# Reordering the pieces of a software-pipelined cross-attention iteration on TensorE, VectorE and ScalarE

## The chip, the cores and the metric

The kernel runs on one core of a Trainium2 chip (trn2). The metric is the device time of one execution in microseconds, the median over several executions. TensorE, VectorE (DVE in the profile), ScalarE (ACT), GpSimd (POOL) and SyncE (SP) each run their own list of instructions in the order written and meet only through semaphores.

## The reference

Two transformer-like layers over `x` of 32 x 64 tokens of 256 channels, with a context of 32 x 256 positions of 128 channels. Six stages each add to `x`: cross attention with 16 heads, causal self attention, a quantised gated FFN, cross attention with one wide head, causal self attention, and a mixture of 32 experts with top 8. The change touches the first stage alone:

```python
Q = (x @ Wq.T).reshape(B, xN, NUM_HEADS, HEAD_DIM)      # x is layer-normalised, 16 heads of 16
KV = (z @ Wkv.T).reshape(B, zN, 2, NUM_HEADS, HEAD_DIM) # z is the context
attn = jnp.einsum('bqhd,bkhd->bhqk', Q, K) * SCALE
attn = jax.nn.softmax(attn, axis=-1)
O = jnp.einsum('bhqk,bkhd->bqhd', attn, V).reshape(B, xN, DIM)
return O @ Wo.T
```

## The kernel before

The first stage is `cross_heads`. The 2048 tokens form 16 tiles of 128 tokens, two sequences each; one iteration `i` of the stage is one tile. An iteration has eight score groups `k` (0 to 7), each of two heads for both sequences: 128 rows (two heads by 64 queries) by 2 x 256 keys, one PSUM bank of 512 columns.

The pieces on TensorE, with the line under which the profile shows them:

- `scores(i, u, half)` (L383): 16 matmuls that fill banks 0 to 3 with four score groups. It waits until the four exps that read these banks before are done.
- `turn(i, k)` (L395): four 128x128 transposes of the exponentials of group k into bank 4 (`TB`). There is one such bank, so it waits for exps k and for the copy of the transposes before it.
- `mix(i, u, g)` (L410): 32 small matmuls, probabilities by V, for the groups 2g and 2g+1, into bank 5. It waits for the copy `turned(i, 2g+1)`.
- `mixed` (L419): four transposes of the head outputs of a tile. `tail2` (L230) and `tail3` (L474): transpose of the normalised output and the projection with Wo.
- `normed` (L230), `qproj` (L435), `kproj` (L448 to L450) and `vproj` (L459 to L461) for the tile `i + 1`: transposes of the normalised x, and the projections. `kproj` and `vproj` come twice in an iteration and share bank 6.

On VectorE: `rowmax(i, k)` (L536) takes the negated maximum of a score bank, `turned(i, k)` (L542) copies the transposes of bank 4 into `PT`, `denominators` (L549) and `normalise` (L554) follow `mixed`, `add_x` (L559) adds to X, `ln_dve` and `ln_dve2` do the layer norm of a tile two ahead. On ScalarE: `exps(i, k)` (L633, two instructions), `k_out` (L645), `v_out` (L655), `q_out` (L640), `o_out` (L662), `ot_out` (L667) and `ln_act` (L241) take results out of PSUM, `cx_high` (L650) rounds the context. GpSimd spreads the queries (`spread`, L742), takes the low half of the context and, late in the pipeline, quantises weights for the third stage. One score group so passes scores, rowmax, exps, turn, turned, mix.

A function `body(i, u, front, mid, tail, late, ld)` on each engine writes out the order of its pieces for one iteration by hand: `front` pieces belong to tile i + 1, `mid` pieces to tile i, `tail` pieces to tile i - 1. `long_pipeline` calls it for i = -1, 0, 1, then `once` (the sums of weights for the quantisation), then a hardware loop over i = 2 to 13, then i = 14, 15 and 16. In the order before, `scores(i + 1, v, 0)` stands last in the body of tile i, and `mix(i, 2)`, `turn(i, 7)` and `mix(i, 3)` stand in the body of tile i + 1.

Of the kernel before, what the change touches and what calls it, by code (L numbers as in the profile page):

```python
# [52 lines left out]
def opening(i):  # L53

    return isinstance(i, int) and i == -1
# [229 lines left out]
def cross_heads(nc, ctx, env):  # L285
# [52 lines left out]
    with nc.Block() as block:  # L338
# [32 lines left out]
        def _(eng):  # L371
# [18 lines left out]
            def turn(i, k):  # L390
                eng.wait_ge(c_exp, NS * i + k + 1)
                reach(eng, c_te, NS * i + k)
                for b in range(2):
                    for kt in range(2):
                        ins = eng.transpose(ps[:, TB, (2 * b + kt) * P:(2 * b + kt + 1) * P],  # L395
                                            Pr[:, k % NP, b, kt * P:(kt + 1) * P], ident[:, :])
                ins.then_inc(c_t, 1)
# [79 lines left out]

            def body(i, u, front, mid, tail, late, ld):
                v = 1 - u
                if tail:  # L480
                    mix(i - 1, v, 2)
                    turn(i - 1, 7)
                if front:
                    normed(i + 1, v)
                    kproj(i + 1, v, 0)
                if mid:
                    turn(i, 0)
                if tail:
                    mix(i - 1, v, 3)
                if front:  # L490
                    vproj(i + 1, v, 0)
                if mid:
                    turn(i, 1)
                if tail:
                    mixed(i - 1)
                if front:
                    qproj(i + 1, v)
                if mid:
                    turn(i, 2)
                    scores(i, u, 1)  # L500
                    turn(i, 3)
                    mix(i, u, 0)
                if front:
                    vproj(i + 1, v, 1)
                if mid:
                    turn(i, 4)
                    mix(i, u, 1)
                if tail:
                    tail2(i - 1, v)
                if mid:  # L510
                    turn(i, 5)
                if front:
                    kproj(i + 1, v, 1)
                if tail:
                    tail3(i - 1, v)
                if mid:
                    turn(i, 6)
                if front:
                    scores(i + 1, v, 0)

            def weight_sums():

# [7 lines left out]
        @block.vector  # L530
        def _(eng):
            g["give"](eng, "vector")

            def rowmax(i, k):
                eng.wait_ge(c_s, NS * i + k + 1)
                eng.tensor_reduce(mx[:, k % NP, :], ps[:, k % NP, :].rearrange("p (a n) -> p a n", a=2),  # L536
                                  AX.X, ALU.max, negate=True).then_inc(c_max, 1)

            def turned(i, k):
                eng.wait_ge(c_t, NS * i + k + 1)  # L540
                reach(eng, c_pv, NG * i + k // 2 - 1)
                eng.tensor_copy(PT[:, k % 4, :, :, :], ps[:, TB, :]).then_inc(c_te, 1)  # L542

            O = ps[:, OB, 0:HEADS * OW].rearrange("p (n c) -> p n c", c=OW)

            def denominators(t):
                eng.wait_ge(c_ot, t + 1)
                reach(eng, c_on, t)
                eng.reciprocal(rden[:, :].unsqueeze(2), O[:, :, HD:HD + 1]).then_inc(c_rd, 1)  # L549

            def normalise(t, u):
                eng.wait_ge(c_rd, t + 1)
                reach(eng, c_t2, t - 1)
                eng.tensor_tensor(On[:, u, :].rearrange("p (n d) -> p n d", d=HD), O[:, :, 0:HD],  # L554
                                  rden[:, :].unsqueeze(2).to_broadcast([P, HEADS, HD]), ALU.mult).then_inc(c_on, 1)

            def add_x(t):
                eng.wait_ge(c_wo, t + 1)
                eng.tensor_tensor(X[:, t, :], ps[:, FB, 0:DIM], X[:, t, :], ALU.add).then_inc(s_xdone, 1)  # L559

            def body(i, u, front, mid, tail, late, ld):
                v = 1 - u
                if opening(i):
                    ln_dve(eng, 0, 0, 0)
                    ln_dve2(eng, 0, 0, 0)
                if tail:
                    turned(i - 1, 6)
                if mid:
                    rowmax(i, 0)
                    rowmax(i, 1)  # L570
                    rowmax(i, 2)
                if tail:
                    turned(i - 1, 7)
                if mid:
                    rowmax(i, 3)
                    turned(i, 0)
                if further(i):
                    ln_dve(eng, 0, i + 2, u)
                elif closing(i):
                    ln_dve(eng, 1, 0, v)  # L580
                if mid:
                    turned(i, 1)
                if tail:
                    denominators(i - 1)
                    normalise(i - 1, v)
                if mid:
                    turned(i, 2)
                    rowmax(i, 4)
                    turned(i, 3)
                    rowmax(i, 5)  # L590
                    rowmax(i, 6)
                    turned(i, 4)
                    rowmax(i, 7)
                    turned(i, 5)
                if further(i):
                    ln_dve2(eng, 0, i + 2, u)
                elif closing(i):
                    ln_dve2(eng, 1, 0, v)
                if tail:
                    add_x(i - 1)  # L600

            def weight_scales():

                eng.wait_ge(q_sum, 1)
                eng.tensor_scalar(wsc[:, :], ps[:, FB, 0:3], 1.0 / (DIM * INNER), 1e-5, ALU.mult,
                                  ALU.max).then_inc(q_sc, 1)
                eng.wait_ge(q_sc, 1)
                eng.reciprocal(wrs[:, :], wsc[:, :]).then_inc(q_rs, 1)
                Vs = g["Vs"]
                eng.memset(Vs[:, :, :, :, :].rearrange("p u n b c -> p (u n b c)"), 0.0).then_inc(s_half, 1)  # L610
                eng.wait_ge(s_half, 3)
                for e in range(2):
                    eng.memset(Vs[SEQ * e:SEQ * (e + 1), :, :, :, 2 * HD + e].rearrange("p u n b -> p (u n b)"),
                               1.0).then_inc(s_half, 1)

            eng.memset(g["mhalf"][:, :], -0.5).then_inc(s_half, 1)
            eng.memset(g["epsc"][:, :], EPS).then_inc(s_half, 1)
            long_pipeline(eng, body, weight_scales)

            eng.wait_ge(s_w1, 16 * len(g["late_loads"]))  # L620
            for n in (2, 5):
                eng.tensor_scalar(g["bqs"][n][:, :], g["bqk"][n][:, 0:2], SCALE, None, ALU.mult)
            eng.tensor_copy(g["identb"][:, :], ident[:, :])

        @block.scalar
        def _(eng):
# [50 lines left out]
            def body(i, u, front, mid, tail, late, ld):  # L677
                v = 1 - u
                if opening(i):
                    cx_high(0, 0, 1)  # L680
                if mid:
                    exps(i, 0)
                    exps(i, 1)
                if front:
                    ln_act(eng, 0, i + 1, v, FB)
                    k_out(i + 1, v, 0)
                if tail:
                    o_out(i - 1)
                if mid:
                    exps(i, 2)  # L690
                if front:
                    v_out(i + 1, v, 0)
                if tail and known(i, 2):
                    weight_part(0)
                if mid:
                    exps(i, 3)
                if front:
                    q_out(i + 1, v)
                if further(i):
                    cx_high(i + 2, u, ld if u else ld + 1)  # L700
                if tail and known(i, 2):
                    weight_part(1)
                if mid:
                    exps(i, 4)
                    exps(i, 5)
                if front:
                    v_out(i + 1, v, 1)
                if tail:
                    ot_out(i - 1, v)
                if mid:  # L710
                    exps(i, 6)
                if tail and known(i, 2):
                    weight_part(2)
                if mid:
                    exps(i, 7)
                if front:
                    k_out(i + 1, v, 1)
# [1502 lines left out]
```

## Time and profile before

| | |
|---|---|
| time of three executions | 1338.34, 1343.69, 1344.62 us, median 1343.69 |
| the profiled execution | 1338.34 us, span of its profile 1336.5 us |
| first stage in the profile | `scores(0, 0)` starts at 18.44 us, the last `add_x` at 274.17 us |
| busy share of the span | TensorE 91%, VectorE 60%, ScalarE 49%, GpSimd 42% |
| granted TensorE clock, mean | 0.965 of full speed |

Times are microseconds from the start of the span. A row of the timeline gives start, duration, engine, line, operation, output and inputs, and how many instructions are merged in it. Square brackets give the idle time of the engine before it and what ended that idle time. A matmul's duration includes the time for its results to drain, so the next one starts before it ends; what a piece costs TensorE is the distance from its start to the start of the next piece that didn't wait.

### The profile page before, as it was taken

The numbers are of one execution on the slowest core, as the hardware profiler recorded it, in microseconds if no ns is written. First come the engines' busy times: TensorE is split into PE (matmuls) and PEld (weight loads), VectorE is DVE, ScalarE is ACT, GpSimd is POOL, SyncE is SP. The second block draws the span as 40 slices with busy tenths as digits, with TensorE's granted clock in tenths as the row PEclk, the third lists the DMA queues.
The fourth block names the chain that finished last, engine by engine and source line by source line (L and its number), as shares of the span: only waits on it lengthen the run. The fifth ranks groups of instructions, "written<-read, shape, count | busy, mean of one in ns | idle before, by whom it ended". The sixth has DMA issues, their size and how long they took to land. (4 is left out here: it accounts for less than half of the span.)

```text
span 1336.5 us, 30356 instructions
## 1 busy us (share of the span) xinstructions
PE 1212.8 (91%) x9776; PEld 950.0 (71%) x9776; DVE 807.1 (60%) x1822; ACT 654.0 (49%) x1374; POOL 556.2 (42%) x794
## 2 busy tenths in 40 slices
PE   6899999879996767998886899999999999999998
PEld 4677777657773435876664578888888788888886
DVE  3688888757775993548887764444444444444443
ACT  4766666534544984444443533433334344443332
POOL 3244444457773331437775433333333233333332
PEclk9999999989997996899998999999999999999999
DMA  7200000000000001200000033333333333333331
GB/s 252 79 18 16 16 16 8 2 1 1 0 0 1 0 0 40 64 25 1 0 0 25 27 119 117 111 110 110 110 110 110 119 120 114 111 110 111 110 110 58
DMA packets 34041, 81.88 MB, mean 61 GB/s; under 512 B 4356, under 2 KB 11524, under 8 KB 33992
## 3 DMA queue, kind: packets, MB, share of 16 engines
q1 hardware_dynamic: 32952, 80.21, 18.6%
q10 hardware_dynamic: 1040, 1.05, 0.2%
q8 instruction: 27, 0.44, 0.1%
q14 instruction: 22, 0.18, 0.0%
HBM read 78.87 MB, written 2.38 MB: 61 GB/s over the span
## 5 line engine op out<-in xcount | busy, mean ns | idle before, releaser
L2156 POOL TENSOR_TENSOR sw<-sg,wb 128x512 f32<-128x512 f32 x136 | 176.7, 1299 | 397.6 <-ACT sg L2055 382.6
L2110 DVE TENSOR_TENSOR a<-sw,ps 128x512 f32<-128x512 f32 x136 | 93.5, 687 | 234.8 <-POOL sw L2156 234.8
L2060 ACT ACTIVATE ah<-a 128x512 fp32r<-128x512 f32 x136 | 85.9, 632 | 285.9 <-DVE a L2110 277.0
L1983 PE MATMUL ps<-Hh,wh 128*128 128x512 f32 x544 | 215.8, 397 | 3.2 <-DVE wl L2096 2.7
L1985 PE MATMUL ps<-Hh,wl 128*128 128x512 f32 x544 | 213.8, 393 | 0.0
L1984 PE MATMUL ps<-Hl,wh 128*128 128x512 f32 x544 | 213.1, 392 | 0.0
L633 ACT ACTIVATE Pr<-ps,mx 128x256 f32<-128x256 f32 x256 | 104.1, 480 | 62.2 <-DVE mx L536 62.2
L2114 DVE TENSOR_TENSOR al<-a,ah 128x512 fp32r<-128x512 f32 x136 | 94.2, 692 | 62.0 <-ACT ah L2060 58.5
L1983 PEld LDWEIGHTS ps<-Hh,wh 128*128 128x128 f32 x544 | 102.4, 188 | 26.1 <-issue 4.4
L1985 PEld LDWEIGHTS ps<-Hh,wl 128*128 128x128 f32 x544 | 102.7, 189 | 24.2
L1984 PEld LDWEIGHTS ps<-Hl,wh 128*128 128x128 f32 x544 | 102.5, 189 | 22.8
L1996 PE MATMUL ps<-ah,wh 128*128 128x512 f32 x272 | 108.2, 398 | 0.3
L1998 PE MATMUL ps<-ah,wl 128*128 128x512 f32 x272 | 107.4, 395 | 0.0
L1997 PE MATMUL ps<-al,wh 128*128 128x512 f32 x272 | 106.0, 390 | 0.0
L542 DVE COPY PT<-ps 128x512 f32<-128x512 f32 x128 | 88.2, 689 | 28.8 <-PE ps L395 26.5
L2055 ACT ACTIVATE sg<-ps 128x512 f32<-128x512 f32 x136 | 81.3, 598 | 47.2 <-PE ps L1985 47.2
L395 PE MATMUL ps<-ident,Pr 128*128 128x128 f32 x512 | 80.6, 280 | 12.9 <-DVE PT L542 11.8
L536 DVE TENSOR_REDUCE mx<-ps 128x2 f32<-128x512 f32 x128 | 83.3, 683 | 10.9 <-PE ps L383 10.8
L1112 POOL TENSOR_TENSOR Sm<-Sm,mx 128x512 f32<-128x512 f32 x64 | 66.9, 1045 | 50.1 <-DVE mx L965 49.5
L1119 POOL TENSOR_TENSOR Kbd<-KT,mask 128x256 f32<-128x256 f32 x128 | 79.7, 644 | 17.6 <-ACT KT L1068 14.9
L395 PEld LDWEIGHTS ps<-ident,Pr 128*128 128x128 f32 x512 | 57.6, 142 | 32.1 <-ACT Pr L633 17.9
L1057 ACT ACTIVATE Pr<-Sm 128x512 f32<-128x512 f32 x64 | 40.3, 630 | 72.9 <-POOL Sm L1112 72.9
(233 smaller groups left out, 2456.2 us busy)
## 6 DMA issues: line engine op xcount, KB each, us to landing
wb<-token_weights SPq DMA_DIRECT2D x66, 512.0 KB, 3.6
raw<-in_ew SPq DMA_DIRECT2D x68, 384.0 KB, 3.1
cx<-in_ctxT SPq DMA_DIRECT2D x16, 256.0 KB, 2.8
cT<-in_ctxT SPq DMA_DIRECT2D x16, 256.0 KB, 2.7
X<-in_x SPq DMA_DIRECT2D x1, 1536.0 KB, 7.3
wqkv<-in_wqkv SPq DMA_DIRECT2D x2, 768.0 KB, 5.5
raw3g<-in_wg SPq DMA_DIRECT2D x1, 1024.0 KB, 5.1
raw3u<-in_wu SPq DMA_DIRECT2D x1, 1024.0 KB, 7.2
```

Source lines behind the costliest of these rows:

```text
L395: ins = eng.transpose(ps[:, TB, (2 * b + kt) * P:(2 * b + kt + 1) * P], Pr[:, k % NP, b, kt * P:(kt + 1) * P], ident[:, :])
L542: eng.tensor_copy(PT[:, k % 4, :, :, :], ps[:, TB, :]).then_inc(c_te, 1)
L633: ins = eng.activation(Pr[:, k % NP, b, :], ps[:, k % NP, b * CTX:(b + 1) * CTX], ACT.Exp, bias=mx[:, k % NP, b:b + 1])
L1983: eng.matmul(ps[:, bank, :], wh[:, u, w], HhT[:, c, cols], start=(c == 0), stop=False)
L1984: eng.matmul(ps[:, bank, :], wh[:, u, w], HlT[:, c, cols], start=False, stop=False)
L1985: ins = eng.matmul(ps[:, bank, :], wl[:, u, w], HhT[:, c, cols], start=False, stop=(c == 1))
L1996: eng.matmul(bank, wh[:, u, w], ah[:, tt, :], start=first, stop=False)
L1997: eng.matmul(bank, wh[:, u, w], al[:, tt, :], start=False, stop=False)
L1998: ins = eng.matmul(bank, wl[:, u, w], ah[:, tt, :], start=False, stop=last)
L2110: eng.tensor_tensor(a[:, tt, :], sw[:, tt, :], ps[:, UB[tt], :], ALU.mult).then_inc(m_a, 1)
L2114: eng.tensor_tensor(al[:, tt, :], a[:, tt, :], ah[:, tt, :].bitcast(F32), ALU.subtract).then_inc(m_al, 1)
L2156: eng.tensor_tensor(sw[:, tt, :], sg[:, tt, :], wb[:, u, tt * UT:(tt + 1) * UT], ALU.mult).then_inc(m_sw, 1)
```

## The change

Only the order of calls in three `body` functions of `cross_heads` changes. No instruction is added or removed, and waits, tiles and banks stay.

- TensorE: `scores(i, u, 0)` moves from the end of the body before to the head of its own body. `mix(i, 2)` and `turn(i, 7)` move from the head of the next body to the end of their own, so that `turn(i, 7)` comes right before `scores(i + 1, 0)`. `kproj(0)` comes before `normed`; `turn(i, 1)` after `mixed`; `mix(i, 0)` and `vproj(1)` before `turn(i, 3)` and `scores(i, 1)`; `mix(i, 1)` and `tail2` before `turn(i, 4)`; `tail3` before `turn(i, 5)` and `kproj(1)` after it.
- VectorE: `turned(i - 1, 7)` comes ahead of the four rowmax, `turned(i, 0)` ahead of `rowmax(i, 3)`; `denominators` and `normalise` move ahead of `turned(i, 1)`, `ln_dve` behind `turned(i, 2)`, `rowmax(i, 4)` behind `turned(i, 3)`, `turned(i, 6)` to the end of its own body.
- ScalarE: `k_out(0)` and `o_out` come between `exps(i, 0)` and `exps(i, 1)`, `ln_act` after `exps(i, 1)`, `v_out(1)` ahead of `exps(i, 4)`, `ot_out` between `exps(i, 4)` and `exps(i, 5)`.

```diff
@@ -477,46 +477,46 @@
 
             def body(i, u, front, mid, tail, late, ld):
                 v = 1 - u
-                if tail:
-                    mix(i - 1, v, 2)
-                    turn(i - 1, 7)
-                if front:
-                    normed(i + 1, v)
-                    kproj(i + 1, v, 0)
-                if mid:
-                    turn(i, 0)
+                if mid:
+                    scores(i, u, 0)
                 if tail:
                     mix(i - 1, v, 3)
                 if front:
+                    kproj(i + 1, v, 0)
+                    normed(i + 1, v)
+                if mid:
+                    turn(i, 0)
+                if front:
                     vproj(i + 1, v, 0)
-                if mid:
-                    turn(i, 1)
                 if tail:
                     mixed(i - 1)
+                if mid:
+                    turn(i, 1)
                 if front:
                     qproj(i + 1, v)
                 if mid:
                     turn(i, 2)
+                    mix(i, u, 0)
+                if front:
+                    vproj(i + 1, v, 1)
+                if mid:
+                    turn(i, 3)
                     scores(i, u, 1)
-                    turn(i, 3)
-                    mix(i, u, 0)
-                if front:
-                    vproj(i + 1, v, 1)
-                if mid:
-                    turn(i, 4)
                     mix(i, u, 1)
                 if tail:
                     tail2(i - 1, v)
                 if mid:
-                    turn(i, 5)
-                if front:
-                    kproj(i + 1, v, 1)
+                    turn(i, 4)
                 if tail:
                     tail3(i - 1, v)
                 if mid:
+                    turn(i, 5)
+                if front:
+                    kproj(i + 1, v, 1)
+                if mid:
                     turn(i, 6)
-                if front:
-                    scores(i + 1, v, 0)
+                    mix(i, u, 2)
+                    turn(i, 7)
 
             def weight_sums():
 
@@ -564,29 +564,26 @@
                     ln_dve(eng, 0, 0, 0)
                     ln_dve2(eng, 0, 0, 0)
                 if tail:
-                    turned(i - 1, 6)
+                    turned(i - 1, 7)
                 if mid:
                     rowmax(i, 0)
                     rowmax(i, 1)
                     rowmax(i, 2)
+                    turned(i, 0)
+                    rowmax(i, 3)
                 if tail:
-                    turned(i - 1, 7)
-                if mid:
-                    rowmax(i, 3)
-                    turned(i, 0)
+                    denominators(i - 1)
+                    normalise(i - 1, v)
+                if mid:
+                    turned(i, 1)
+                    turned(i, 2)
                 if further(i):
                     ln_dve(eng, 0, i + 2, u)
                 elif closing(i):
                     ln_dve(eng, 1, 0, v)
                 if mid:
-                    turned(i, 1)
-                if tail:
-                    denominators(i - 1)
-                    normalise(i - 1, v)
-                if mid:
-                    turned(i, 2)
+                    turned(i, 3)
                     rowmax(i, 4)
-                    turned(i, 3)
                     rowmax(i, 5)
                     rowmax(i, 6)
                     turned(i, 4)
@@ -596,6 +593,8 @@
                     ln_dve2(eng, 0, i + 2, u)
                 elif closing(i):
                     ln_dve2(eng, 1, 0, v)
+                if mid:
+                    turned(i, 6)
                 if tail:
                     add_x(i - 1)
 
@@ -680,12 +679,14 @@
                     cx_high(0, 0, 1)
                 if mid:
                     exps(i, 0)
-                    exps(i, 1)
-                if front:
-                    ln_act(eng, 0, i + 1, v, FB)
+                if front:
                     k_out(i + 1, v, 0)
                 if tail:
                     o_out(i - 1)
+                if mid:
+                    exps(i, 1)
+                if front:
+                    ln_act(eng, 0, i + 1, v, FB)
                 if mid:
                     exps(i, 2)
                 if front:
@@ -700,14 +701,14 @@
                     cx_high(i + 2, u, ld if u else ld + 1)
                 if tail and known(i, 2):
                     weight_part(1)
+                if front:
+                    v_out(i + 1, v, 1)
                 if mid:
                     exps(i, 4)
-                    exps(i, 5)
-                if front:
-                    v_out(i + 1, v, 1)
                 if tail:
                     ot_out(i - 1, v)
                 if mid:
+                    exps(i, 5)
                     exps(i, 6)
                 if tail and known(i, 2):
                     weight_part(2)
```

## Rows read from the trace of the kernel before

**Rows 1.** Busy time by window: us, busy us per engine, clock, DMA share, GB/s.

```profile
50.00:60.00 10.00, 7.20 (x103) 5.88 (x104) 6.35 (x14) 4.29 (x11) 0.00 (x0) 0.83 0.01 2
160.62:175.84 15.22, 14.66 (x231) 11.81 (x230) 12.37 (x23) 10.28 (x25) 6.88 (x13) 1.00 0.06 17
252.00:270.00 18.00, 13.52 (x274) 9.73 (x274) 13.49 (x24) 7.75 (x19) 10.84 (x23) 1.00 0.01 2
```

**Rows 2.** Timeline of TensorE over one iteration of the loop.

```profile
158.46 0.47 PE L448 MATMUL ps<-cxh,wkvh 128*128 128x512 f32 x1
...
159.23 1.02 PE L474 MATMUL ps<-wo,OnT 128*128 128x256 f32 x4
...
160.09 0.60 PE L395 MATMUL ps<-ident,Pr 128*128 128x128 f32 x4
...
160.62 1.15 PE L383 MATMUL ps<-KT,Qbd 32*128 32x256 f32 x16
...
164.41 0.63 PE L395 MATMUL ps<-ident,Pr 128*128 128x128 f32 x4 [0.55 <-DVE PT L542]
...
164.97 0.65 PE L410 MATMUL ps<-PT,V 128*32 128x64 f32 x32
...
165.56 0.39 PE L459 MATMUL ps<-wkvh,cxh 128*128 128x256 f32 x1
...
166.38 0.60 PE L395 MATMUL ps<-ident,Pr 128*128 128x128 f32 x4
...
166.81 0.60 PE L419 MATMUL ps<-ident,OS 128*128 128x128 f32 x4
...
167.25 1.06 PE L435 MATMUL ps<-hT,wq 128*128 128x128 f32 x8
...
168.14 0.60 PE L395 MATMUL ps<-ident,Pr 128*128 128x128 f32 x4
...
168.67 1.15 PE L383 MATMUL ps<-KT,Qbd 32*128 32x256 f32 x16
...
169.75 0.66 PE L395 MATMUL ps<-ident,Pr 128*128 128x128 f32 x4
...
175.85 0.50 PE L383 MATMUL ps<-KT,Qbd 32*128 32x256 f32 x4
```

**Rows 3.** Timeline of VectorE and ScalarE behind the `scores` of 160.62.

```profile
161.78 1.89 DVE L536 TENSOR_REDUCE mx<-ps 128x2 f32<-128x512 f32 x3 [0.28 <-PE ps L383]
...
162.59 1.57 ACT L633 ACTIVATE Pr<-ps,mx 128x256 f32<-128x256 f32 x4 [2.16 <-DVE mx L536]
...
163.59 0.68 DVE L542 COPY PT<-ps 128x512 f32<-128x512 f32 x1
```

**Rows 4.** Timeline of iteration 0: `k_out` and the `vproj` behind it.

```profile
22.04 0.62 ACT L645 ACTIVATE KT<-ps 128x512 f32<-128x512 f32 x1
...
22.72 0.39 PE L459 MATMUL ps<-wkvh,cxh 128*128 128x256 f32 x1 [0.83 <-ACT KT L645]
```

**Rows 5.** Timeline of iteration 15, which has no front pieces, and the tail.

```profile
251.83 1.15 PE L383 MATMUL ps<-KT,Qbd 32*128 32x256 f32 x16
...
257.13 0.63 PE L395 MATMUL ps<-ident,Pr 128*128 128x128 f32 x4 [0.29 <-DVE PT L542]
...
258.63 0.63 PE L395 MATMUL ps<-ident,Pr 128*128 128x128 f32 x4 [0.42 <-DVE PT L542]
...
259.19 1.15 PE L383 MATMUL ps<-KT,Qbd 32*128 32x256 f32 x16
...
261.97 0.66 PE L395 MATMUL ps<-ident,Pr 128*128 128x128 f32 x4 [0.47 <-ACT Pr L633]
...
269.41 0.68 PE L419 MATMUL ps<-ident,OS 128*128 128x128 f32 x4 [0.72 <-ACT OS L662]
270.12 0.26 DVE L549 RECIPROCAL rden<-ps 128x16 f32<-128x16 f32 x1 [2.14 <-PE ps L419]
270.41 0.42 DVE L554 TENSOR_TENSOR On<-ps,rden 128x256 f32<-128x256 f32 x1
```

More of the change, by code:

```diff
@@ L490, in body @@
                 if front:
+                    kproj(i + 1, v, 0)
[3 more added lines that the diff above has]
+                if front:
                     vproj(i + 1, v, 0)
+                if tail:
+                    mixed(i - 1)
                 if mid:
                     turn(i, 1)
-                if tail:
-                    mixed(i - 1)
                 if front:
@@ L499, in body @@
                     turn(i, 2)
-                    scores(i, u, 1)
-                    turn(i, 3)
                     mix(i, u, 0)
@@ L505, in body @@
                 if mid:
-                    turn(i, 4)
+                    turn(i, 3)
+                    scores(i, u, 1)
                     mix(i, u, 1)
@@ L510, in body @@
                 if mid:
+                    turn(i, 4)
+                if tail:
+                    tail3(i - 1, v)
+                if mid:
                     turn(i, 5)
@@ L513, in body @@
                     kproj(i + 1, v, 1)
-                if tail:
-                    tail3(i - 1, v)
                 if mid:
                     turn(i, 6)
-                if front:
-                    scores(i + 1, v, 0)
+                    mix(i, u, 2)
+                    turn(i, 7)
             def weight_sums():
@@ L581, in body @@
                 if mid:
-                    turned(i, 1)
-                if tail:
-                    denominators(i - 1)
-                    normalise(i - 1, v)
-                if mid:
-                    turned(i, 2)
+                    turned(i, 3)
                     rowmax(i, 4)
-                    turned(i, 3)
                     rowmax(i, 5)
@@ L682, in body @@
                     exps(i, 0)
+                if front:
+                    k_out(i + 1, v, 0)
+                if tail:
+                    o_out(i - 1)
+                if mid:
                     exps(i, 1)
@@ L685, in body @@
                     ln_act(eng, 0, i + 1, v, FB)
-                    k_out(i + 1, v, 0)
-                if tail:
-                    o_out(i - 1)
                 if mid:
```

## The prediction

> **What bounds the kernel now.** The change stays inside the first stage, so I read the busy time by window first, for one loop iteration of that stage. In 15.22 us TensorE is busy 14.66, VectorE 12.37, ScalarE 10.28 and GpSimd 6.88 [rows 1]: TensorE sets the pace, and only its waits can be won back. The timeline of TensorE over the same iteration shows where the waits are. One stands out: 0.55 us before `turn(i, 0)` at 164.41, ended by VectorE's copy L542 [rows 2]. The timeline of VectorE and ScalarE says why. `scores(i, 0)` starts at 160.62; VectorE takes three rowmax from 161.78 and only then `turned(i - 1, 7)` at 163.59, which frees bank 4; TensorE goes on 0.82 after that copy started [rows 2, 3]. So in the order before 3.79 us pass from the scores to `turn(i, 0)`.
>
> **What TensorE's pieces cost when nothing waits**, from start to start [rows 2]: scores 1.08 (168.67 to 169.75), turn 0.53 (168.14 to 168.67), mix 0.59, vproj 0.82, mixed 0.44, qproj 0.89, kproj 0.77 (158.46 to 159.23), tail3 0.86. The whole iteration without its wait is 15.2 - 0.55 = about 14.65. The change alters no piece, so 14.65 is the floor of the new order too. It could win 0.55 us an iteration at most; the question is what it then waits for.
>
> **Three latencies** decide that, and the trace of before shows each of them uncovered.
> - Scores to the first turn of that half (rowmax, two exps, turn): 2.78. It is seen in iteration 15, scores at 259.19 and `turn(15, 4)` at 261.97, which waited 0.47 for ScalarE's exp [rows 5]. Iteration 15 has no `vproj(1)` there; in the loop its 0.82 of work covered that wait. I use 2.79.
> - Turn to next turn through the single bank 4 (transposes, copy, transposes): 1.50. It is seen from 257.13 to 258.63, with 0.42 of wait for L542 though `mixed` stood between [rows 5].
> - Copy start to the turn or mix that it releases: 0.82 (163.59 to 164.41) [rows 2, 3].
>
> **The change part by part.** I replay the new TensorE order, t = 0 at `scores(i, 0)`.
>
> *Head of the iteration.* `turned(i - 1, 7)` now runs while TensorE is still in the scores, before the first rowmax, so the 0.55 goes. In its place `turn(i, 0)` waits for the exps: work ahead of it is scores 1.08, mix 0.59, kproj 0.77 and `normed`, two transposes, about half of mixed, 0.22, together 2.66; the chain gives 2.79. Wait 0.13.
>
> *Middle.* `k_out(0)` now stands right behind `exps(i, 0)`, whose result is there at 2.67 (2.79 less 0.12 of signalling). `vproj(0)` followed `k_out`'s start by 0.68 [rows 4]: 2.72 + 0.68 = 3.40, wait 0.08. `mixed` follows at 4.22, turn 1 at 4.66. `denominators` now comes before `turned(i, 1)`: reciprocal 0.71 after mixed, normalise 0.29 later [rows 5], so 5.22, and with most of its 0.42 the copy starts at 5.56, though the transposes were ready about 5.34. It frees bank 4 for turn 2 at 5.56 + 0.82 = 6.38, where the work (turn 0.53, qproj 0.89) ended at 6.08. Wait 0.30. Then turn, mix, vproj, turn, 0.53 + 0.59 + 0.82 + 0.53, puts `scores(i, 1)` at 8.85. Of ScalarE's work ahead of exps 3 the ends lie before 7, so `turn(i, 3)` doesn't wait.
>
> *Second half of the scores.* This is the large term. Before, `turn(i, 3)`, `mix(i, 0)` and `vproj(1)` stood between `scores(i, 1)` and `turn(i, 4)`: 1.98 on top of the 1.08 of scores, more than the 2.79 of the chain. All three now stand ahead of the scores. Left behind are `mix(i, 1)` 0.59 and `tail2`, two transposes, about 0.3. So TensorE reaches `turn(i, 4)` at 8.85 + 1.97 and goes on at 8.85 + 2.79 = 11.64. Wait 0.82. VectorE and ScalarE are free at that time (the copy of turn 3 starts at 9.0), so the chain is neither longer nor shorter than in rows 5. Behind the waiting turn stand `tail3`, `kproj(1)` and everything else of TensorE.
>
> *End.* Turns 4, 5, 6 and 7 follow with tail3 (0.53 + 0.86 = 1.39), kproj (1.30) and a mix (1.12) between them, each less than the 1.50 of the loop over bank 4. Waits 0.11, 0.20, 0.38: `turn(i, 7)` is at 11.64 + 4.50 = 16.14 and the next `scores(i + 1, 0)` at 16.67. Before, `scores(i + 1, 0)` stood between turn 6 and turn 7 and covered that loop.
>
> *Sum for one iteration*: waits 0.13 + 0.08 + 0.30 + 0.82 + 0.11 + 0.20 + 0.38 = 2.02 in place of 0.55; 16.67 in place of 15.2: +1.45.
>
> *VectorE, ScalarE and GpSimd.* The other moves cost nothing by themselves: an iteration has 16.67 - 12.4 = 4.3 us of room on VectorE and 6.4 on ScalarE, and the pieces named above are the ones that TensorE meets late. If that cover were gone, each would cost its own duration, 0.4 to 0.7. The context loads keep SP's order and depend on GpSimd's low halves, which have 9 us of room an iteration. Nothing on GpSimd is waited for sooner than before: the scores that need the spread queries now come 1.1 us later.
>
> *How often.* Iterations 3 to 14 are twelve regular ones (six of them from 160.62 to 251.83 take 15.2 each [rows 2, 5]): 12 x 1.45 = 17.4. Iterations 0, 1, 2 and 15 lack pieces or hold the weight sums; some of their waits lie beside ones that they have already. I count them between nothing and 1.45 and take 0.6 each, an estimate: +2.5. Sum: +20. The sum stands on the profiled execution, 1338.3 + 20 = 1358. That was the lowest of three and the median is 5.4 higher; I see no reason that the new kernel's median should lie on the lowest, so 1343.7 + 20 = **1363.5 us**.
>
> *Bounds.* Low: were the middle waits (0.08 and 0.30) nothing and the four odd iterations free, +1.07 x 12 = 13. High: if ScalarE's pieces in the middle also hold turn 1 and turn 3, by one `o_out` or v_out of about 0.4 more, 1.9 x 16 = 30.
>
> **TensorE's clock.** The new iteration is idle in short pieces, 2.0 of 16.7 us. The nearest stretch is iteration 15 and the tail, 252 to 270, busy 13.52 of 18 us, and the clock stayed at 1.00 (2.4 GHz) there; between 50 and 60, busy 7.20 of 10, it was granted 0.83, part of the time at 1.2 GHz [rows 1]. At 88% busy the new iteration lies on the side of the first. I take no cost from the clock.
>
> The Trainium skill, "TensorE: Matmul & The Clock Gate", section "Why this matters for your kernels", advises against idle gaps of TensorE between bursts of matmuls, since they bring it back to its half rate. By that rule the added waits could cost more than their own length; by the row of 252 to 270, with more idle time, they don't. The rule speaks for the rival "clock" below.
>
> **The rivals.**
> - *Main case*, the replay: 1363.5, own range 1355 to 1371. Chance 0.82.
> - *The loop over bank 4 hides* (milder): the waits at the end vanish since VectorE is less loaded there, 0.69 less an iteration, +0.76 x 12 = 9, about 1353. Against it: the 1.50 was measured with VectorE free [rows 5]. Chance 0.05.
> - *Clock*: it falls as it did from 50 to 60. A mean of 0.83 is a third of the time at half speed. The part of the new iteration that TensorE itself paces is 16.67 - 2 x 2.79 - 4.5 = 6.6 us; a third of it doubled is 2.2 an iteration, x 16 = 35 more: about 1398. Chance 0.04.
> - *No change*: the waits of 2.02 are half covered, as the odd iterations and the prologue gain what the loop loses (`kproj` before `normed` there). Between 1337 and 1350.4. Chance 0.05.
> - *Faster*, one mechanism: the half of the scores before `turn(i, 4)`. If rowmax could start on a bank as soon as its own two matmuls are done, well before the 16th, the chain of 2.79 would shrink to the 1.97 of work beside it; it decides below 1.97. With the loop over bank 4 also covered the 0.55 is won and 16 x 0.55 = 8.8 gives 1335. Against it: in rows 3 the first rowmax started 1.16 after the scores, with 0.28 of VectorE waiting for nothing else. Chance 0.04.
>
> **How the numbers follow.** A difference of 0.5% (6.7 us) is about what a measurement of this kernel can tell from none. Faster by more is the last rival, 0.04; within it is "no change", 0.05, and a little of the milder case, 0.06 in all; slower 0.90. The range goes from 1353 (+9 on the median) to 1373 (+30): it takes in the bounds of the sum and leaves out the clock, the two rivals below, and runs that fall outside, under 0.2 together.
>
> **What the profile after would show.** In one loop iteration: scores to scores 16.7 us; the wait before `turn(i, 0)` down from 0.55 to about 0.1 and now ended by ScalarE's L633 and not VectorE's L542; a wait of 0.8 before the first turn behind `scores(i, 1)`, ended by L633; turns 4 to 7 at distances of 1.5, the waits ended by L542; busy time of all pieces unchanged and the clock of the stage at 1.00; the stages behind it unchanged and some 20 us later. I would be wrong if the turns follow each other closer than 1.5, if the scores-to-turn chain is shorter than 2.79, or if the middle (turn 0 to `scores(i, 1)`, 6.06 by the replay) holds waits that I missed.

## The result

The changed kernel takes 1363.16 us (four executions, 1362.0 to 1363.73), the kernel before 1343.62 (four, 1338.34 to 1344.62): ratio 1.0152, 95% interval 1.0125 to 1.018. It is slower by 19.5 us; 1363.5 was forecast. The profiled execution has a span of 1359.6 us against 1336.5.

Where it went, by the starts of `scores(i, 0)` in both traces and of the second stage's first matmul:

| stretch | before, us | after, us | difference |
|---|---|---|---|
| start to `scores(0, 0)` | 18.44 | 15.28 | -3.2 |
| iteration 0 | 13.72 | 17.42 | +3.7 |
| iterations 1 and 2 | 37.14 | 36.18 | -1.0 |
| iterations 3 to 14 | 182.53 | 203.03 | +20.5 |
| iteration 15 to the second stage | 25.2 | 25.7 | +0.5 |
| first stage in all | 277.1 | 297.6 | +20.5 |
| stages 2 to 5 (no edit) | 473.2 | 474.9 | +1.7 |
| stage 6 (no edit) | 586.2 | 587.1 | +0.9 |

The twelve regular iterations carry all of it: 15.21 us each before, 16.92 after. The busy time of TensorE in them is no argument: durations overlap and count draining. The distances between starts are. This is TensorE's timeline of one iteration of the changed kernel, with `scores(i, 0)` at 170.67 and `scores(i, 1)` at 179.47. It answers to [rows 2], where the iteration of the kernel before stands.

```profile
170.67 1.15 PE L383 MATMUL ps<-KT,Qbd 32*128 32x256 f32 x16
...
173.53 0.66 PE L395 MATMUL ps<-ident,Pr 128*128 128x128 f32 x4
174.01 0.38 PE L459 MATMUL ps<-wkvh,cxh 128*128 128x256 f32 x1
...
176.98 0.63 PE L395 MATMUL ps<-ident,Pr 128*128 128x128 f32 x4 [0.20 <-DVE PT L542]
...
179.47 1.15 PE L383 MATMUL ps<-KT,Qbd 32*128 32x256 f32 x16
180.54 0.65 PE L410 MATMUL ps<-PT,V 128*32 128x64 f32 x32
181.13 0.44 PE L230 MATMUL ps<-ident,On 128*128 128x128 f32 x2
182.25 0.66 PE L395 MATMUL ps<-ident,Pr 128*128 128x128 f32 x4 [0.68 <-ACT Pr L632]
182.74 1.03 PE L474 MATMUL ps<-wo,OnT 128*128 128x256 f32 x4
183.87 0.63 PE L395 MATMUL ps<-ident,Pr 128*128 128x128 f32 x4
184.25 0.48 PE L448 MATMUL ps<-cxh,wkvh 128*128 128x512 f32 x1
...
185.37 0.63 PE L395 MATMUL ps<-ident,Pr 128*128 128x128 f32 x4 [0.18 <-DVE PT L542]
...
186.96 0.63 PE L395 MATMUL ps<-ident,Pr 128*128 128x128 f32 x4 [0.38 <-DVE PT L542]
187.75 1.15 PE L383 MATMUL ps<-KT,Qbd 32*128 32x256 f32 x16 [0.17 <-issue]
```

Four things to see. From `scores(i, 0)` to `turn(i, 0)` (173.53) 2.86 us pass and not 3.79: the wait of 0.55 for VectorE's copy is gone. The row shows no idle time, but the turn starts 0.06 behind the end of its exps (173.47), so it is the exps that set it. `turn(i, 4)` at 182.25 comes 2.78 after `scores(i, 1)` and waited for ScalarE's exp (L632 here): the row gives 0.68 of idle time, counted from the end of the drained matmul; from `tail2` (181.13) to that turn it is 1.12, where `tail2` alone takes 0.27 (first experiment, from 176.70 to 176.97). So the wait, counted from start to start, is 0.85. Turns 4 to 7 follow at 1.62, 1.50 and 1.59, the last two behind waits for the copy L542. And `turn(i, 2)` waited 0.20 for that copy.

By window, columns as in [rows 1], the twelve iterations had the full clock:

```profile
68.88:271.91 203.03, 183.85 (x2761) 140.93 (x2760) 145.13 (x261) 121.36 (x299) 80.40 (x141) 1.00 0.04 12
```

The odd iterations did not all have it. First iteration 0 of the changed kernel, then iteration 2 of the kernel before:

```profile
15.28:32.70 17.42, 14.52 (x190) 10.90 (x189) 10.96 (x19) 9.99 (x24) 4.07 (x7) 0.90 0.87 311
```

```profile
50.78:69.30 18.52, 16.49 (x232) 13.45 (x233) 13.57 (x27) 10.62 (x26) 6.34 (x11) 0.91 0.06 16
```

Iteration 0 was granted 1.00 before and 0.90 after: behind waits of 1.05 and 0.88 us for exps, before the turns at 26.73 and 28.26, the clock was 0.54 from 30.0 to 32.7, and a turn took 0.98 and not 0.6. In iteration 2 it is the other way round, 0.91 before and 1.00 after, and the changed kernel is 0.9 shorter there.

The start of the kernel, after and then before. After, the context's `kproj` (L448) goes first at 7.91; before, `normed` (L230) stood ahead of it and waited for the normalised x until 9.60.

```profile
7.91 0.80 PE L448 MATMUL ps<-cxh,wkvh 128*128 128x512 f32 x1 [7.91 <-POOL cxl L735]
...
11.69 1.21 PE L435 MATMUL ps<-hT,wq 128*128 128x128 f32 x8
...
15.28 1.15 PE L383 MATMUL ps<-KT,Qbd 32*128 32x256 f32 x16
```

```profile
9.60 0.66 PE L230 MATMUL ps<-ident,h 128*128 128x128 f32 x2 [9.60 <-DVE h L218]
9.91 0.78 PE L448 MATMUL ps<-cxh,wkvh 128*128 128x512 f32 x1
...
13.67 1.91 PE L435 MATMUL ps<-hT,wq 128*128 128x128 f32 x8
```

### The profile page after: what moved, and what is told of

Same layout as the page of the kernel before. It is cut to its first block and busy times, and to the rows that moved or that the text cites. A ratio compares the mean times of both kernels' runs of the same rounds, so it can differ in the third digit from the quotient of the medians.

```text
span 1359.6 us, 30342 instructions
## 1 busy us (share of the span) xinstructions
PE 1223.5 (90%) x9768; PEld 948.6 (70%) x9776; DVE 805.8 (59%) x1822; ACT 651.4 (48%) x1374; POOL 555.4 (41%) x794
## 3 DMA queue, kind: packets, MB, share of 16 engines
q10 hardware_dynamic: 1040, 1.05, 0.2%
## 5 line engine op out<-in xcount | busy, mean ns | idle before, releaser
L632 ACT ACTIVATE Pr<-ps,mx 128x256 f32<-128x256 f32 x256 | 107.6, 497 | 91.6 <-DVE mx L536 91.5
L542 DVE COPY PT<-ps 128x512 f32<-128x512 f32 x128 | 88.3, 690 | 62.6 <-PE ps L395 62.6
L395 PE MATMUL ps<-ident,Pr 128*128 128x128 f32 x512 | 81.6, 282 | 29.6 <-ACT Pr L632 14.9
L395 PEld LDWEIGHTS ps<-ident,Pr 128*128 128x128 f32 x512 | 54.9, 142 | 54.8 <-ACT Pr L632 34.1
L1120 POOL TENSOR_TENSOR Kbd<-KT,mask 128x256 f32<-128x256 f32 x128 | 79.5, 642 | 17.6 <-ACT KT L1069 15.0
L743 POOL TENSOR_TENSOR Qbd<-Qs,oddmask 128x512 f32<-128x512 f32 x16 | 16.6, 1040 | 155.3 <-ACT Qs L639 155.3
```

The lines of the kernel that those rows point to most:

```text
L632: ins = eng.activation(Pr[:, k % NP, b, :], ps[:, k % NP, b * CTX:(b + 1) * CTX], ACT.Exp, bias=mx[:, k % NP, b:b + 1])
```

## The experiments

Times of whole executions carry a spread that has nothing to do with the edits (below, last experiment), so each verdict rests on the first stage: above all the length of a regular iteration (from `scores(3, 0)` to `scores(15, 0)`, divided by 12), and beside it the start of the second stage, which also holds the clock of the odd iterations. All regular iterations below had a granted clock of 1.00. In the timelines the line numbers L383 (scores), L395 (turn) and L410 (mix) are as before.

### The middle put back

```diff
@@ TensorE
                 if mid:
                     turn(i, 2)
+                    scores(i, u, 1)
+                    turn(i, 3)
                     mix(i, u, 0)
                 if front:
                     vproj(i + 1, v, 1)
                 if mid:
-                    turn(i, 3)
-                    scores(i, u, 1)
                     mix(i, u, 1)
@@ VectorE
-                    turned(i, 3)
                     rowmax(i, 4)
+                    turned(i, 3)
@@ ScalarE
-                if front:
-                    v_out(i + 1, v, 1)
                 if mid:
                     exps(i, 4)
+                    exps(i, 5)
+                if front:
+                    v_out(i + 1, v, 1)
                 if tail:
                     ot_out(i - 1, v)
                 if mid:
-                    exps(i, 5)
                     exps(i, 6)
```

> The changed kernel with its middle put back: turn 3, mix 0 and vproj(1) stand behind scores(i, 1) again, rowmax 4 ahead of turned 3, v_out(1) behind exps 5. My theory (the uncovered chain from scores to turn 4, 2.8 us, costs 0.8 an iteration): the 0.8 of wait before turn(i, 4) ended by the exp is gone, the distance from scores(i, 1) to turn(i, 4) is made of work alone, and an iteration of the loop takes 16.0 and not 16.85; the waits of 0.1 to 0.4 before turns 5 to 7 stay; about 1351 us. Rival (the slowdown is the order at the end of the iteration, the loop over bank 4, and ScalarE's order in the first half): the iteration stays within 0.3 of 16.85, about 1360 us.

Measured: 1355.14 us, ratio to the kernel before 1.0129 (1.0096 to 1.0162); iteration 16.44 (16.34 and 16.61 by turns); second stage at 290.7. TensorE from `scores(i, 1)` on:

```profile
172.96 1.15 PE L383 MATMUL ps<-KT,Qbd 32*128 32x256 f32 x16
...
176.70 0.44 PE L230 MATMUL ps<-ident,On 128*128 128x128 f32 x2
176.97 0.60 PE L395 MATMUL ps<-ident,Pr 128*128 128x128 f32 x4
177.86 1.13 PE L474 MATMUL ps<-wo,OnT 128*128 128x256 f32 x4 [0.29 <-ACT OnT L666]
178.83 0.60 PE L395 MATMUL ps<-ident,Pr 128*128 128x128 f32 x4
```

The wait before `turn(i, 4)` (176.97) is gone, as expected. Only 0.48 of the 0.8 was won: `tail3` (L474) now waited 0.29 for ScalarE's `ot_out`, and from turn 4 to turn 5 it is 1.86 and not 1.62. The rival, that the middle doesn't matter, is refuted; that this edit alone wins 0.8 is too.

### ScalarE's order then mended

```diff
                 if mid:
                     exps(i, 4)
-                    exps(i, 5)
-                if front:
-                    v_out(i + 1, v, 1)
                 if tail:
                     ot_out(i - 1, v)
                 if mid:
+                    exps(i, 5)
+                if front:
+                    v_out(i + 1, v, 1)
+                if mid:
                     exps(i, 6)
```

> The changed kernel with its middle put back as in e1_middle_back, and ot_out ahead of exps 5 and v_out(1) on ScalarE. There the iteration took 16.34 and 16.61 by turns and not 16.0, and tail3 waited 0.3 for ot_out, which stood behind v_out(1). My theory (a second wait, of tail3 for ScalarE's ot_out, took back what the first gave): the wait before tail3 goes, turn 4 to turn 5 is 1.5 and not 1.86, the iteration 15.98 and 16.25, about 1351 us. Rival (the missing 0.35 is something else, such as the late turn 4): within 0.1 of 16.34 and 16.61.

Measured: 1357.68 us, ratio 1.0101 (1.0065 to 1.0137); iteration 16.18 (16.08 and 16.34 by turns); second stage at 286.2, which is 4.5 sooner than without the edit.

```profile
171.26 1.15 PE L383 MATMUL ps<-KT,Qbd 32*128 32x256 f32 x16
...
175.27 0.60 PE L395 MATMUL ps<-ident,Pr 128*128 128x128 f32 x4
175.91 1.13 PE L474 MATMUL ps<-wo,OnT 128*128 128x256 f32 x4
176.87 0.60 PE L395 MATMUL ps<-ident,Pr 128*128 128x128 f32 x4
```

The row of `tail3` (175.91) shows no wait any more, though it still starts 0.06 behind the end of `ot_out` (175.85), and turn 4 to turn 5 is 1.60. So 0.26 of the missing 0.34 was that wait for ScalarE. With both, the middle gives 0.74 of the 0.82 that the prediction gave to the wait before `turn(i, 4)`. The median of whole executions went the other way (1357.7 after 1355.1), inside both intervals.

### TensorE's order put back alone

The TensorE part of the first experiment's edit, without the VectorE and ScalarE parts.

> As the kernel before it in this list, but TensorE's order alone is put back; VectorE takes turned 3 ahead of rowmax 4 and ScalarE takes v_out(1) ahead of exps 4. My theory: v_out(1) now waits for a vproj(1) that comes 2.2 us after scores(i, 1) and holds exps 4 behind it, so 0.6 of the 0.8 comes back as a wait before turn(i, 4), ended by ScalarE; 16.4 to 16.5 an iteration. Rival (ScalarE has room enough, its order is free): 16.0, as with all three orders put back.

Measured, one execution: 1365.93 us; iteration 16.85 (16.76 and 17.04 by turns); second stage at 298.1.

```profile
162.64 1.15 PE L383 MATMUL ps<-KT,Qbd 32*128 32x256 f32 x16
...
167.28 0.66 PE L395 MATMUL ps<-ident,Pr 128*128 128x128 f32 x4 [0.47 <-ACT Pr L632]
```

`turn(i, 4)` waited 0.47 for the exp again, 4.64 after the scores where it was 4.01 with all three orders put back: `exps(i, 4)` stands behind `v_out(1)`, which now waits for a late `vproj(1)`. The edit to TensorE alone won 0.07 of the 0.48. I had expected 16.4 to 16.5 and it is worse; that the orders of the engines hang together holds all the more. The second stage starts no sooner than in the changed kernel (297.6), since iteration 1 took 20.67 us at a granted clock of 0.92, and 18.56 at 1.00 there.

### The middle alone, on the kernel before

```diff
@@ TensorE (kernel before)
                 if mid:
                     turn(i, 2)
-                    scores(i, u, 1)
-                    turn(i, 3)
                     mix(i, u, 0)
                 if front:
                     vproj(i + 1, v, 1)
                 if mid:
-                    turn(i, 4)
+                    turn(i, 3)
+                    scores(i, u, 1)
                     mix(i, u, 1)
                 if tail:
                     tail2(i - 1, v)
                 if mid:
-                    turn(i, 5)
+                    turn(i, 4)
                 if front:
                     kproj(i + 1, v, 1)
+                if mid:
+                    turn(i, 5)
                 if tail:
                     tail3(i - 1, v)
@@ VectorE: turned(i, 3) ahead of rowmax(i, 4)
@@ ScalarE: v_out(1) ahead of exps 4, ot_out ahead of exps 5
```

`kproj(1)` and `tail3` stand here the other way round than in the changed kernel: `kproj(1)` between turns 4 and 5, `tail3` between 5 and 6.

> The kernel before, with only the middle of the change: mix 0 and vproj(1) ahead of turn 3, scores(i, 1) behind it, mix 1 and tail2 ahead of turn 4, turned 3 ahead of rowmax 4, v_out(1) ahead of exps 4, and kproj(1) and tail3 ahead of turns 5 and 6. scores(i + 1, 0) stays at the end of the body and turn 7 behind it. My theory: the wait of 0.55 before turn(i, 0) stays, one of 0.8 before turn(i, 4) comes, and 0.2 to 0.3 at turns 5 and 6: 16.2 to 16.4 an iteration, about 1360 us. Rival (the middle is harmless, the loss comes from moving scores(i, 0) to the head): within 0.2 of 15.2, 1344 us.

Measured: 1355.77 us, ratio 1.0111 (1.0078 to 1.0143); iteration 16.43; second stage at 296.7.

```profile
155.46 1.15 PE L383 MATMUL ps<-KT,Qbd 32*128 32x256 f32 x16
...
159.25 0.63 PE L395 MATMUL ps<-ident,Pr 128*128 128x128 f32 x4 [0.56 <-DVE PT L543]
...
165.44 1.15 PE L383 MATMUL ps<-KT,Qbd 32*128 32x256 f32 x16
...
168.22 0.66 PE L395 MATMUL ps<-ident,Pr 128*128 128x128 f32 x4 [0.68 <-ACT Pr L634]
...
169.85 0.63 PE L395 MATMUL ps<-ident,Pr 128*128 128x128 f32 x4 [0.27 <-DVE PT L543]
...
171.91 1.15 PE L383 MATMUL ps<-KT,Qbd 32*128 32x256 f32 x16
```

Both waits stand in one iteration: 0.56 before `turn(i, 0)` (159.25, 3.79 after its scores, as in [rows 2]) and 0.68 before `turn(i, 4)` (168.22, again 2.78 after its scores), then 0.27 at turn 5. The middle alone costs 1.22 an iteration. The rival that the loss came from moving `scores(i, 0)` is refuted as the sole cause. The parts don't add: put onto the kernel before, the middle costs 1.22; taken out of the changed kernel and mended, it gives 0.74. The mended kernel of the second experiment still takes 0.97 more than the kernel before and 1.56 more than the 14.62 reached below. Its starts account for most of the 1.56: 0.86 at the end (4.67 us from turn 4 to turn 7, for 3.81 of work), about 0.2 each before turn 0 and turn 2, and 0.13 on average for the cut of the hardware loop, next. No run put back the end by itself.

### The same order with the loop cut elsewhere

```diff
-                if mid:
-                    scores(i, u, 0)
                 if tail:
                     mix(i - 1, v, 3)
...
                     turn(i, 6)
                     mix(i, u, 2)
                     turn(i, 7)
+                if front:
+                    scores(i + 1, v, 0)
```

> The changed kernel with the same order of all instructions in the loop, but the loop is cut at another place: scores(i + 1, 0) stands at the end of the body and not scores(i, 0) at its head. In the changed kernel the iterations take 16.82 and 17.08 by turns, the longer where the hardware loop turns back. My theory (TensorE's instruction supply is late at the turn of the loop when the long scores group stands behind the cut): every iteration takes 16.8. Rival (the alternation has to do with the two buffers or with ScalarE): 16.82 and 17.08 by turns as before.

In the changed kernel, this start of `scores(i, 0)` and the next, at 170.67 above, are 16.82 apart; the one behind it, at 187.75, comes 17.08 later:

```profile
153.85 1.15 PE L383 MATMUL ps<-KT,Qbd 32*128 32x256 f32 x16 [0.17 <-issue]
```

With the cut moved, 16.86 and 16.86:

```profile
155.78 1.15 PE L383 MATMUL ps<-KT,Qbd 32*128 32x256 f32 x16
...
172.64 1.15 PE L383 MATMUL ps<-KT,Qbd 32*128 32x256 f32 x16
...
189.50 1.15 PE L383 MATMUL ps<-KT,Qbd 32*128 32x256 f32 x16
```

The alternation is gone and the mean is 16.83 in place of 16.92; each iteration is 0.04 longer than the shorter kind was, which I can't explain. The body covers two iterations, so only every second boundary is the hardware loop's; there, in the changed kernel, TensorE starts the scores 0.79 after turn 7 and not 0.56. In the kernel before, where the scores stand ahead of the cut, the iterations don't alternate either. That the supply of instructions is late there is my reading; no run separates it. What the traces show is the 0.23 to 0.27, and that it goes with the place of the cut. The whole execution was not shorter (1367.64, one execution; second stage at 299.4): iteration 2 took 21.2 us and not 17.6, with a granted clock of 0.92 in it. The mix behind its scores waited 2.68 for VectorE's copy, which I put down to the weight sums, since they now stand behind these scores.

### The copy of turn 1 ahead of normalise

```diff
+                if mid:
+                    turned(i, 1)
                 if tail:
                     denominators(i - 1)
                     normalise(i - 1, v)
                 if mid:
-                    turned(i, 1)
                     turned(i, 2)
```

> The changed kernel with turned(i, 1) put back ahead of denominators and normalise. My theory (a term of 0.2 to 0.3 in the middle is turn 2 waiting for a copy that stands behind normalise): the wait of 0.20 before turn(i, 2) goes and the iteration is 0.2 shorter, 16.65 and 16.9. Rival (turn 2 is held by exps 2 or by something right behind): less than 0.05 shorter.

Measured, one execution: 1364.88 us; iteration 16.78, 0.14 less; second stage at 295.6.

```profile
172.76 0.66 PE L395 MATMUL ps<-ident,Pr 128*128 128x128 f32 x4
...
176.00 0.63 PE L395 MATMUL ps<-ident,Pr 128*128 128x128 f32 x4
176.55 0.65 PE L410 MATMUL ps<-PT,V 128*32 128x64 f32 x32
```

The row of `turn(i, 2)` (176.00) shows no wait any more, and it comes 3.24 after turn 0 and not 3.45. It is now 1.51 behind turn 1 (174.49), which is the loop over bank 4 and no longer a wait for normalise. In every second iteration the mix behind it starts 0.72 and not 0.55 after turn 2. It also waits for normalise, but that ends 0.48 and 0.47 after turn 2 in both kinds of iteration and doesn't explain the difference, which stays open. A term of 0.2 is there, and 0.14 of it can be had.

### The one wait of the kernel before, by one moved call

```diff
@@ VectorE (kernel before)
                 if mid:
                     rowmax(i, 0)
                     rowmax(i, 1)
-                    rowmax(i, 2)
                 if tail:
                     turned(i - 1, 7)
                 if mid:
+                    rowmax(i, 2)
                     rowmax(i, 3)
```

> The kernel before, with one call moved: VectorE takes turned(i - 1, 7) ahead of rowmax(i, 2) and not behind it. My theory (the 0.55 us wait of before is bank 4 held by a late copy, nothing else): the wait before turn(i, 0) goes, the iteration is 14.65 to 14.75 and not 15.2, in all 7 to 8 us less, ratio 0.994 to 0.995. Rival (another chain stands right behind it, the exps at 2.79 after the scores or VectorE's own load): 15.1 or more, ratio 0.999 or more.

Measured: 1335.61 us (twelve executions), ratio 0.9955 (0.9934 to 0.9976); iteration 14.62; second stage at 268.8.

```profile
156.20 1.15 PE L383 MATMUL ps<-KT,Qbd 32*128 32x256 f32 x16
...
158.57 0.68 DVE L542 COPY PT<-ps 128x512 f32<-128x512 f32 x1
...
159.39 0.63 PE L395 MATMUL ps<-ident,Pr 128*128 128x128 f32 x4
...
170.83 1.15 PE L383 MATMUL ps<-KT,Qbd 32*128 32x256 f32 x16
```

`turn(i, 0)` (159.39) comes 3.19 after the scores, and its row shows no wait. The iteration reaches the 14.65 that the prediction called the floor. All of the shown wait, 0.59 an iteration, was to be had on VectorE alone, with TensorE's order untouched.

The 14.65 is no floor in the strict sense, since idle time in a row is counted from the drained end of the matmul before, and short waits don't show. `turn(i, 0)` still starts 0.82 after the start of the copy (158.57) that frees bank 4, and 0.35 behind the last matmuls of `kproj`, where `tail3` follows these after 0.23. From `tail2` to turn 5 it is 0.45 both here and in the kernel before, and 0.27 in the first experiment, where nothing holds the turn. By these starts some 0.3 of waiting is left in an iteration of 14.62, an estimate.

### The version that beats both

```diff
@@ TensorE (kernel before, with the edit above)
-                if front:
+                if opening(i):
+                    kproj(i + 1, v, 0)
+                    normed(i + 1, v)
+                elif front:
                     normed(i + 1, v)
                     kproj(i + 1, v, 0)
@@ ScalarE
-                if front:
+                if opening(i):
+                    k_out(i + 1, v, 0)
+                    ln_act(eng, 0, i + 1, v, FB)
+                elif front:
                     ln_act(eng, 0, i + 1, v, FB)
                     k_out(i + 1, v, 0)
```

> The kernel before with two edits: turned(i - 1, 7) ahead of rowmax(i, 2) as in e3_copy_before_rowmax2, and kproj ahead of normed in the first body alone (on ScalarE k_out ahead of ln_act there), which the changed kernel has too and whose first scores start 3.2 us earlier. My theory (the start is bound by the context, which is there before the normalised x): iteration 14.62, first scores at 15.3 to 15.7 us, ratio to the kernel before 0.993, 2.5 to 3 us below e3_copy_before_rowmax2. Rival (the early start is given back in iterations 0 to 2, which wait for the weights and for ScalarE): the same time as e3_copy_before_rowmax2, ratio 0.9955.

Measured: 1334.28 us (eight executions), ratio 0.9933 (0.991 to 0.9955). The first scores start at 15.37, an iteration takes 14.62, the second stage starts at 264.1: 13.0 sooner than in the kernel before and 4.7 sooner than with the first edit alone.

```profile
15.37 1.15 PE L383 MATMUL ps<-KT,Qbd 32*128 32x256 f32 x16
...
152.72 1.15 PE L383 MATMUL ps<-KT,Qbd 32*128 32x256 f32 x16
...
167.35 1.15 PE L383 MATMUL ps<-KT,Qbd 32*128 32x256 f32 x16
```

In the medians the two versions differ by 1.3 us, less than their intervals can tell; that the second edit gains anything is shown in the first stage only. Of the 4.7 us there, 2.8 come at the start, less 0.4 in iteration 0. Most of the rest lies in iteration 2 (17.47 us at a granted clock of 1.00, and 18.52 at 0.91 with the first edit alone) and behind iteration 15 (0.95 and 0.87), so it goes with the clock. Against the changed kernel this version is 29 us faster by the medians.

### The same two kernels again

> The kernel before, unchanged, profiled once more. In ten profiles so far the code between the first stage and the last, which no edit touches, took 472.5 to 483.7 us, the longer the lower its granted TensorE clock (0.92 to 0.90). Theory (that part differs by execution, from the clock): first stage and last stage as in the first profile within 0.3 us (first matmul of the second stage at 277.1), the part between anywhere in 472 to 484 us. Rival (it is fixed by when the kernel's second stage starts): 473.2 again.

> The changed kernel, unchanged, profiled once more, for the same question. Theory: first matmul of the second stage at 297.6 within 0.5 us, the part between the first stage and the last anywhere in 472 to 484 us. Rival: 474.9 again.

First and last starts of the first matmul line of the second stage and of the last stage (the two starts are the numbers behind the durations), in the first profile of before, then in both repeats.

```profile
L899 PE MATMUL ps<-hT,wqkv x512: 274/275/581, 277.1 to 712.5; 128*128 128x128 f32 x171
...
L1983 PE MATMUL ps<-Hh,wh x544: 392/394/628, 750.3 to 1322.7; 128*128 128x512 f32 x182
```

```profile
L899 PE MATMUL ps<-hT,wqkv x512: 274/275/580, 276.6 to 715.1; 128*128 128x128 f32 x171
...
L1983 PE MATMUL ps<-Hh,wh x544: 388/394/764, 754.5 to 1327.4; 128*128 128x512 f32 x182
```

```profile
L900 PE MATMUL ps<-hT,wqkv x512: 275/275/580, 297.5 to 737.5; 128*128 128x128 f32 x171
...
L1984 PE MATMUL ps<-Hh,wh x544: 388/394/791, 775.4 to 1349.2; 128*128 128x512 f32 x182
```

The first stage repeats within 0.5 us (277.1 and 276.6; 297.6 and 297.5), a little more than the 0.3 expected for before. The stretch between, 473.2 and 474.9 at first, is 477.9 in both repeats: it goes with the execution. Over all twelve profiles it runs from 472.5 (granted clock 0.92) to 483.7 (0.90), with the same code.

## Why the prediction was right

*What bounded the kernel*: right, and shown: one VectorE call moved by one place takes the 0.55 away and brings the iteration to 14.62. The floor itself was read a little too high, by the waits that the rows hide.

*The head*: right in kind; 2.86 and not 2.79 from scores to turn 0. *The middle*: 5.94 from turn 0 to `scores(i, 1)` and not 6.06; the wait before `vproj(0)`, 0.08, isn't there (174.01 is 0.48 behind the turn); the wait before turn 2 is 0.20 and not 0.30. *The second half of the scores*: 2.78 against 2.79 forecast, the best term of the sum (wait 0.85, forecast 0.82); it appeared at 2.78 in the kernel before, the changed one and the one with the middle alone. *The end*: 4.71 and not 4.50 from turn 4 to turn 7. *Missed*: the 0.23 to 0.27 at every second boundary, from the cut of the loop. Together 16.92 in place of 16.67.

*How often and the rest*: here the size was off. The twelve iterations cost 20.5 and not 17.4. The four odd ones, which I counted at 0.6 each without working them out, cost nothing in sum: iteration 0 lost 3.7, the start won 3.2, iteration 2 won 0.9, and the stretch behind iteration 15 lost 0.5. Of the 3.7, 1.8 goes with the middle (15.58 us with it put back, against 17.42), about 0.9 of that with the clock, an estimate: the kernel with the copy of turn 1 moved had a granted clock of 1.00 in iteration 0 and took 16.50. For the rest, the change also brings turn 7 and a mix into this iteration; no run separates that. The start was the oversight: I named `kproj` ahead of `normed` in the rival "no change" and priced it nowhere, though in the trace of before TensorE waited until 9.60 for h while GpSimd's low half of the context, all that `kproj` waits for, had ended at 8.22. It started 2.0 earlier after the change. The other 1.2 us come from slower matmuls in the kernel before: the eight of `qproj` took 1.56 us up to the next piece (1.91 in the row at 13.67) and 0.97 after (1.21 at 11.69), and the rows of the `vproj` behind them last 0.41 and not 0.28. The clock column gives 1.00 in both stretches, so the cause stays open. The two errors, 3.1 too little and 2.5 too much, cancel by luck; the first-stage sum of 20 against 20.5 looks better than its terms.

*The base*: taking the median of before and not the profiled execution was right. The repeats say why: executions of one kernel differ by some 5 us in stages that the change doesn't touch. That 1363.5 meets the measured 1363.2 to 0.3 us is luck too, as the interval of the ratio leaves anything from 16.8 to 24.2 us of loss open.

*The rivals*: the loop over bank 4 hides: refuted, 1.62, 1.50 and 1.59 between turns. Clock: refuted for the twelve regular iterations, 1.00 over all of them. In the odd ones the clock did have a part, in terms that nearly cancel: the clock fell to 0.90 in iteration 0 and rose from 0.91 to 1.00 in iteration 2. No change and faster: refuted by the ratio. Rowmax didn't start earlier than 1.16 after the scores in the changed kernel either (171.83 after 170.67 in its timeline).

The Trainium skill, "TensorE: Matmul & The Clock Gate", Part 3, under "The mechanism", says that TensorE may pull weight loads ahead but starts and ends its matmuls strictly in the order of the program. By that rule nothing behind a waiting `turn(i, 4)` can fill its wait; the trace agrees: `kproj(1)` (L448), whose bank `v_out` had freed at 179.73, stood idle through the wait before `turn(i, 4)` and started at 184.25, in its place behind turn 5.

## What to carry to other kernels

In a hand-ordered pipeline on in-order engines, price a move by the latency chain that it uncovers: from each producer to its first consumer on the same engine, sum the work left between and compare it with the chain's length, which an iteration that lacks some pieces (the last one) shows uncovered. Read short waits from starts too, as the idle time in a row can hide them. Before moving pieces of the busiest engine, look at the engine that releases its one wait: a call moved there may win all of it. Put back or move an order on all engines together, and judge a change of one stage by the starts of its own pieces when the rest of the kernel varies by more than the effect.

## What was not expected of the hardware

- The same order of instructions costs 0.23 to 0.27 us more at the turn of the hardware loop when the loop is cut between turn 7 and the scores, and doesn't alternate when it is cut behind the scores (16.82 and 17.08 against 16.86 and 16.86).
- The loop transposes, copy, transposes is 1.50 behind turn 5, as in [rows 5], but 1.62 behind `turn(i, 4)` and 1.59 behind turn 6: VectorE's copy started 0.78 and 0.75 after the start of those transposes and 0.66 after that of turn 5. Why is open; no run here separates it.
- Stages that no edit touches took between 472.5 and 483.7 us over twelve profiles, at granted clocks from 0.92 down to 0.90.
- The twelve regular iterations of the changed kernel, with waits of up to 0.85 us, kept the granted clock at 1.00 over 203 us. In iteration 0, where TensorE was busy 0.66 of the 2 us from 26 to 28 and waited 1.05 and 0.88, it fell to 0.54 from 30.0 to 32.7.
